# Four-layer graph network: second layer reordered, odd-entry passes spread, the first four heads' key products in column halves

## The chip, the cores and the metric

One Trainium2 chip, all 8 of its cores. Each core runs the same program on one of the 8 batch entries. The metric is the device time in microseconds (us) of the slowest core. Engines: TensorE (PE in the profile, its weight loads PEld), VectorE (DVE), ScalarE (ACT), GpSimd (POOL), SyncE (SP).

## The reference

Four graph layers follow each other on `x` (8 x 1024 x 64) with one adjacency matrix `adj` (1024 x 1024, some rows dense, most sparse). Each takes `h = max(layernorm(x), 0)` and adds its result to `x`. The change lies in the second layer and in the beginning of the third:

```python
# second layer, v = h with row 0 replaced
for _ in range(3):
    effects = adj @ v
    v = relu([v, effects] @ W1.T + b1) @ W2.T + b2
# third layer, for each of 8 heads (HID 128)
hh = h @ Wh[head]
s = (hh @ hh.T) * adj            # zero entries count as -1e16
out_head = softmax(s, axis=2) @ hh + bh[head]
# leaky_relu of the joined heads, then the same layer once more with W_out
```

The first layer (hypergraph attention) and the fourth (normalised adjacency product) are not touched.

## The kernel before

A core holds its entry in SBUF: 1024 nodes in 8 tiles of 128, `xs`, `hn` (the normalised rows, later the values of a step), `adjT` (the adjacency matrix, fp32, tile by tile) and `hT`/`hidT`, feature-major forms with two node halves above each other. PSUM has 8 banks of 512 columns. There is no scheduler: for each engine a function lists its instructions in the order in which it works them off, and semaphores, written by hand, tie the engines together. So a wait holds up everything that is listed behind it on the same engine.

**Second layer** (`v_` semaphores). Its three steps are chained. In a step TensorE makes the rows `v @ w_sum` in `rows_in[a]` (`in_rows`, L1078) and the own term in `hid_in[a]` (L1118) for the two column halves a = 0, 1. VectorE copies the rows into `hn` (`v_out`, L1211 and L1214, one half of the tiles at a time, semaphore `v`). TensorE then adds `adj @ v` to `hid_in` (`neighbour_sum`, L1103), part 0 from tiles 0 to 3 and part 1 from tiles 4 to 7, and ScalarE turns the sum into `hidT` with Relu (L1176). Beside this VectorE prepares the third layer. For each tile of `adjT` it finds by a reduction which columns of a group of 16 rows have an entry (`neighbours`, L1202), makes a 0/1 mask `anyb` of it, TensorE counts positions from it with products with a triangular matrix (L1126, L1129, in bank 3, after the own terms of step 1), VectorE masks them (`pos`, L1225), and `choose` compares them with 1 to 31 (or 35) to make the selection matrices `Sel` (L1232). ScalarE makes a mask `adjM` from `adjT` (L1169).

**Third layer, beginning** (`q_` semaphores; TensorE's list starts behind L1262). `distances` (L1274) gathers mask entries by `Sel` for the octets of groups, 8 blocks in all, four before the heads' key products and four after. Between them the normalised rows of each half, `hn`, which VectorE makes from the result of the last step (`half_statistics`, `half_normalised`), are turned (`half_turned`, L188) and copied by ScalarE into `hT` (`half_ready`, L270). `unread` (L184) issues products whose result nobody reads. Then, per head:

```python
for h in range(HEADS):
    if h >= 4:
        eng.wait_ge(q_["y_s"] if h % 2 == 0 else q_["y_v"], (h - 4) // 2 + 1)
    nc.tensor.matmul(bank[4 + h % 4], Gbd[:, h, :], hT[:, :], start=True, stop=True)
```

(L1295). `Gbd` holds a head's `Wh @ Wh.T` twice on the diagonal, so the product is the head's keys. Each goes to a bank of 4 to 7 and is copied to `Y`, even heads by ScalarE (L1455), odd heads by VectorE (L1521); heads 4 to 7 wait for the bank. ScalarE also splits `hn` into three bf16 pieces `p1`, `p2`, `p3` with VectorE's differences between (`split1`, `rest`, `split2`, `split3`; L1449, L1508, L1451, L1517), and both copy the four banks of `distances` into `far` (`far_out`, L1445 and L1513). ScalarE loads the table for Exp ahead of the `hT` copies (the preload between `half_rooted` and `half_ready`, shown by the profile at L1440).

`gathered(u)`, u = 0 to 15 (L1328), multiplies the three pieces with `Sel`, 12 products each; banks 0 to 5 are used in turn, so from u = 6 on each waits for the copy of u - 6 into `Xc`, made by ScalarE for even u (L1464) and by VectorE for odd u (L1545). `neighbours_turned` (L1340), `scores` and the softmax loop follow.

`other_entries` (L277) is VectorE's check, one pass over each of the 8 tiles of `adjT`, whether it holds entries other than 0 and 1; it counts them in `odd_n`. It has to be done for tiles 0 to 3 before ScalarE, for all before VectorE, overwrites `adjT` with `Xc`. Before, passes 0 to 3 follow VectorE's four `Y` copies, pass 4 comes next, and 5 to 7 behind `far_out(3)`.

## Time and profile before

| | |
|---|---|
| median of 3 runs | 246.15 us (245.56 to 246.46) |
| span of the profiled execution, core 6 (slowest) | 244.9 us |
| spans of the 8 cores | 241.5 to 244.9 us |
| busy: TensorE, VectorE, ScalarE | 220.9, 166.8, 115.5 us |
| mean granted TensorE clock, die 0 and die 1 | 0.982 and 0.980 |
| DMA | 14.22 MB, none issued by the parts that change |

The span runs from the first to the last instruction of a core in one profiled execution; the runs were timed apart from it. Times in the timelines are us from the span's start. Overlapping instructions of TensorE are pipelined, and their ends are modelled: where one row follows another without idle time, the distance of two starts is the better duration. A matmul in fp32 shows as two records.

### The profile page before, as it was taken

How to read it: one execution, taken by the hardware profiler on the slowest of the kernel's cores; microseconds unless marked ns; L12 is line 12 of the kernel's file. 1: busy time of each engine (PE TensorE's matmuls, PEld its weight loads, DVE VectorE, ACT ScalarE, POOL GpSimd, SP SyncE). 2: the span in 40 equal slices, each digit the busy share in tenths (PEclk: the TensorE clock that was granted, in tenths of full speed). 3: DMA queues.
4: the chain of work that ended last, by engine and by line, in shares of the span. 5: the costliest groups of instructions: out<-in, count | busy, mean ns of one | idle time of the engine just before them, and what ended most of it. 6: DMA issues, size and time to landing. Idle time of an engine off the chain costs nothing.

```text
span 244.9 us, 6726 instructions; the slowest of 8 cores (241.5 to 244.9 us)
## 1 busy us (share of the span) xinstructions
PE 220.9 (90%) x2468; PEld 154.3 (63%) x2469; DVE 166.8 (68%) x429; ACT 115.5 (47%) x309; POOL 33.9 (14%) x64
## 2 busy tenths in 40 slices
PE   7969999999868989998998999999899977999981
PEld 7855545778758656765597877777743343677530
DVE  3575858869645999355997577988557568747532
ACT  2521262344234670517343389999566437555100
POOL 5330415866307000000000000000000000000000
PEclk9988779999999999999999999999999999999997
DMA  5999200000000980000000000000059500000001
GB/s 125 285 329 350 92 4 3 5 3 0 3 1 0 171 174 3 0 3 1 4 3 3 3 0 3 3 3 0 3 187 282 219 1 0 3 0 3 0 1 52
DMA packets 2053, 14.22 MB, mean 58 GB/s; under 512 B 224, under 2 KB 224, under 8 KB 736
## 3 DMA queue, kind: packets, MB, share of 16 engines
q1 hardware_dynamic: 1872, 11.64, 15.0%
q0 software_dynamic: 144, 2.10, 4.6%
q8 instruction: 22, 0.36, 0.6%
q14 instruction: 15, 0.12, 0.2%
HBM read 15.57 MB, written 0.26 MB: 65 GB/s over the span
## 4 chain that ended last, share of the span: by engine, by line
PE 43%; DVE 14%; issue 8%; ACT 3%; DVEq 0%; ACTq 0%
PE ps L1103 6%; DVE OT L1202 4%; PE ps L1678 3%; PE ps L1730 3%; PE ps L1375 3%; PE ps L1687 3%; PE ps L283 3%; PE ps L1388 3%; PE ps L1358 3%; PE ps L1328 3%; PE ps L1719 3%; DVE picks L1880 2%; PE ps L184 2%; PE ps L1710 2%; DVE OT L277 2%
## 5 line engine op out<-in xcount | busy, mean ns | idle before, releaser
L184 PE MATMUL ps<-ones 128*128 128x128 f32 x176 | 27.3, 305 | 2.3 <-POOL ones L454 1.6
L184 PEld LDWEIGHTS ps<-ones 128*128 128x128 f32 x176 | 24.7, 217 | 4.4 <-issue 4.3
L1478 ACT ACTIVATE adjM<-ps,nmax 128x128 f32<-128x128 f32 x64 | 22.6, 376 | 0.0
L1103 PE MATMUL ps<-adjT,hn 128*64 128x256 f32 x192 | 21.6, 381 | 0.0
L1103 PEld LDWEIGHTS ps<-adjT,hn 128*64 128x64 f32 x192 | 13.4, 137 | 7.2 <-issue 0.7
L490 POOL TENSOR_TENSOR dd<-dd,beta 128x640 f32<-128x640 f32 x8 | 10.9, 1370 | 22.4 <-DVE beta L941 13.6
L1478 ACT ACTIVATION_READ_ACCUMULATOR adjM<-ps,nmax 128x1 f32 x64 | 13.9, 218 | 0.0
L1866 DVE SCALAR_TENSOR_TENSOR picks<-picks 128x512 f32<-128x512 f32 x16 | 10.0, 687 | 5.0 <-ACT picks L1808 3.6
L1808 ACT ACTIVATE picks<-ps,w_s 128x512 f32<-128x512 f32 x16 | 9.9, 691 | 6.4 <-PE ps L1687 4.4
L1375 PE MATMUL ps<-ident,adjM 128*128 128x128 f32 x64 | 10.1, 280 | 2.9 <-DVE adjM L1561 2.9
L1561 DVE TENSOR_TENSOR adjM<-adjM,rz 128x512 f32<-128x512 f32 x16 | 11.1, 692 | 1.7
L1553 DVE TENSOR_REDUCE nmax<-ps 128x4 f32<-128x512 f32 x16 | 10.9, 687 | 1.8 <-PE ps L1364 1.8
L1328 PE MATMUL ps<-picks,p 128*64 128x248 bf16 (+1 forms) x192 | 11.2, 273 | 0.7 <-DVE adjT L1545 0.7
L497 POOL TENSOR_TENSOR ee<-ee,wgt 128x640 f32<-128x640 f32 x8 | 11.1, 1396 | 4.4 <-DVE ee L935 3.8
L1819 ACT ACTIVATE picks<-picks,ntop 128x1024 f32<-128x1024 f32 x8 | 9.2, 1146 | 4.5 <-DVE ntop L1884 4.4
L1487 ACT ACTIVATE adjM<-ps 128x512 f32<-128x512 f32 x16 | 9.6, 600 | 3.4 <-PE ps L1375 3.4
L1328 PEld LDWEIGHTS ps<-picks,p 128*64 128x64 bf16 x192 | 10.2, 110 | 1.3 <-issue 1.3
L1880 DVE CUSTOM_DVE_ANT_0 picks<-ps,adj 128x1024 f32<-128x1024 f32 x8 | 9.8, 1225 | 1.2 <-DVE tick L1878 0.5
L1719 PE MATMUL ps<-ident,picks 128*128 128x128 f32 x64 | 8.6, 278 | 2.2 <-DVE picks L1889 1.3
L599 PEld LDWEIGHTS ps<-G,sel 64*128 64x128 bf16 x240 | 7.5, 94 | 4.4 <-issue 4.2
L1719 PEld LDWEIGHTS ps<-ident,picks 128*128 128x128 f32 x64 | 6.9, 141 | 5.4 <-issue 5.2
L1169 ACT ACTIVATE adjM<-adjT,far_col 128x512 bf16<-128x512 f32 x16 | 10.1, 710 | 0.0
(329 smaller groups left out, 473.2 us busy)
## 6 DMA issues: line engine op xcount, KB each, us to landing
adjT<-adj_t SPq DMA_DIRECT2D x8, 1024.0 KB, 13.7
adj<-adj_n POOLq DMA_DIRECT2D x1, 2048.0 KB, 15.2
w_s<-w SPq DMA_DIRECT2D x1, 1701.0 KB, 22.0
w_s<-w SPq DMA_DIRECT2D x1, 704.5 KB, 8.1
w_s<-w SPq DMA_DIRECT2D x1, 257.0 KB, 3.3
xs<-x SPq DMA_DIRECT2D x1, 256.0 KB, 2.8
out<-adj SPq DMA_DIRECT2D x1, 256.0 KB, 2.9
```

The costliest lines, as they stand in the source:

```text
L184: nc.tensor.matmul(bank[b][:, 0:P], ones[:, :], ones[:, :], start=True, stop=True)
L490: nc.gpsimd.tensor_tensor(dd[:, t % RING, :, :], dd[:, t % RING, :, :], beta[:, t, :].unsqueeze(2).to_broadcast([P, SLOTS, F]), ALU.mult)\
L497: nc.gpsimd.tensor_tensor(ee[:, t, :, :], ee[:, t, :, :], wgt[:, t, :].unsqueeze(2).to_broadcast([P, SLOTS, F]), ALU.mult)\
L1103: mm = nc.tensor.matmul(hid_in[a][half(par), :], hn[:, q, :], adjT[:, q, at:at + HALF // 2], start=False, stop=q == T - 1, skip_group_chec ...
L1169: nc.scalar.activation(adjM[:, q, par * HALF:(par + 1) * HALF] .rearrange("p (b t r) -> p b t r", t=TT, b=BLOCKS), rows.rearrange("p (t b ...
L1328: mm = nc.tensor.matmul(bank[u % 6][half(par), 0:8 * cap], part[:, q, :], Sel[:, g0, 0:cap, :], start=q == q0 and j == 0, stop=q == q1 - 1 ...
L1375: mm = nc.tensor.transpose(bank[4 + par][:, i * P:(i + 1) * P], Pb[:, s % 2, par, i, :], ident[:, :])
L1478: nc.scalar.activation(Pb[:, s % 2, par, i, :], bank[2 * (s % 2) + par][:, i * COLS:(i + 1) * COLS], ACT.Exp, bias=top_g[:, s, par, i:i + ...
L1553: nc.vector.tensor_reduce(top_g[:, s, par, :], bank[2 * (s % 2) + par].rearrange("p (b c) -> p b c", b=WIDE), X, ALU.max, negate=True).the ...
L1561: nc.vector.tensor_tensor(Pb[:, s % 2, par, :, :], Pb[:, s % 2, par, :, :], rz[:, s, par, :].unsqueeze(2).to_broadcast([P, WIDE, COLS]), A ...
L1719: mm = nc.tensor.transpose(bank[4 + j // 4][:, j % 4 * P:(j % 4 + 1) * P], Po[:, t % 2, j * P:(j + 1) * P], ident[:, :])
L1880: nc.vector.tensor_tensor_reduce(U[:, t % 2, :], ps[:, b:b + 2, :].rearrange("p a n -> p (a n)"), adj16[:, t, :], 1.0, -3.0e38, ALU.mult, ...
```

## The change

- TensorE's position products become a function `positions()` and are called in step 1 between part 0 and part 1 of the neighbour sum, not ahead of both.
- VectorE: the two copies of `v_out(1)` stand behind seven of the eight `neighbours` reductions. The addition of `b2_row` to `xs` and odd-entry pass 0 stand between `anyb` and `pos`. `v_out(2)` stands behind 15 selections, not 31. Pass 1 stands at the end of the second layer, pass 2 behind the normalised rows, passes 3 to 5 behind `Y` copies 1, 3 and 5, passes 6 and 7 behind `far_out(3)`.
- TensorE: the first four heads' key products are made in two column halves. The first head's first half is issued between the two turns of `hn`. Five `unread` products become two. The turned rows stand in banks 3 and 2, not 6 and 7.
- ScalarE: the table load stands behind the four `Y` copies; `p1` is made ahead of `far_out(0)`.

```diff
                 for step in range(MAX_STEPS):
...
-                    if step == 1:
-
-                        eng.wait_ge(v_["anyb"], 1)
...
-                        mm.then_inc(v_["pos"], 1)
                     if step < MAX_STEPS - 1:
                         for part in range(2):
+                            if step == 1 and part == 1:
+                                positions()
                             eng.wait_ge(v_["v"], 2 * step + part + 1)
...
                 v_out(0)
-                for q in range(T):
+                for q in range(T - 1):
                     neighbours(q)
+                v_out(1)
+                neighbours(T - 1)
                 eng.wait_ge(v_["any_"], T)
                 nc.vector.tensor_scalar(anyb[:, :, :], anyf[:, :, :], 0.0, None, ALU.is_gt).then_inc(v_["anyb"], 1)
-                v_out(1)
+                nc.vector.tensor_tensor(xs[:, :, :], xs[:, :, :], w["b2_row"].unsqueeze(1).to_broadcast([P, T, F]),
+                                        ALU.add).then_inc(v_["base"], 1)
+                other_entries(eng, odd, 0, v_["odd_n"])
                 eng.wait_ge(v_["anyb"], 1)
                 eng.wait_ge(v_["pos"], 1)
...
-                choose(range(CAP), 0)
+                choose(range(CAP // 2), 0)
                 v_out(2)
+                choose(range(CAP // 2, CAP), 0)
                 choose(range(CAP, CAP_LAST), SPLIT)
-                nc.vector.tensor_tensor(xs[:, :, :], xs[:, :, :], w["b2_row"].unsqueeze(1).to_broadcast([P, T, F]),
-                                        ALU.add).then_inc(v_["base"], 1)
+                other_entries(eng, odd, 1, v_["odd_n"])
                 eng.wait_ge(v_["base"], 1)
...
+        TURN_BANKS = (3, 2)
...
-                for i in range(2):
-                    half_turned(eng, m2_, i, 6 + i, hn)
-                    unread(2 + i, 5)
+
+                def transformed(h, i):
+                    return nc.tensor.matmul(bank[4 + h % 4][:, half_columns(i)], Gbd[:, h, :], hT[:, half_columns(i)],
+                                            start=True, stop=True)
+                half_turned(eng, m2_, 0, TURN_BANKS[0], hn)
+                unread(2, 5)
+                eng.wait_ge(v_["g_out"], 2)
+                eng.wait_ge(m2_["added"], 2)
+                eng.wait_ge(m2_["ready"], 1)
+                transformed(0, 0)
+                half_turned(eng, m2_, 1, TURN_BANKS[1], hn)
+                for h in range(1, 4):
+                    transformed(h, 0)
                 eng.wait_ge(m2_["ready"], 2)
-                eng.wait_ge(v_["g_out"], 2)
-                for h in range(HEADS):
-                    if h >= 4:
-                        eng.wait_ge(q_["y_s"] if h % 2 == 0 else q_["y_v"], (h - 4) // 2 + 1)
+                for h in range(4):
+                    transformed(h, 1).then_inc(q_["y"], 1)
+                for h in range(4, HEADS):
+                    eng.wait_ge(q_["y_s"] if h % 2 == 0 else q_["y_v"], (h - 4) // 2 + 1)
...
                 for i in range(2):
                     half_rooted(eng, m2_, i)
-                nc.scalar.preload_act_table(ACT.Exp)
...
                 for i in range(2):
-                    half_ready(eng, m2_, i, 6 + i, hT)
+                    half_ready(eng, m2_, i, TURN_BANKS[i], hT)
+                nc.scalar.activation(p1[:, :, :], hn[:, :, :], ACT.Copy).then_inc(q_["split1"], 1)
                 far_out(0)
-                nc.scalar.activation(p1[:, :, :], hn[:, :, :], ACT.Copy).then_inc(q_["split1"], 1)
...
+                nc.scalar.preload_act_table(ACT.Exp)
                 far_out(2)
...
                     half_normalised(eng, m2_, i, xs, hn)
+                other_entries(eng, odd, 2, v_["odd_n"])
...
                     nc.vector.tensor_copy(dst, src).then_inc(q_["y_v"], 1)
-                    other_entries(eng, odd, h // 2, q_["odd_n"])
-                other_entries(eng, odd, T // 2, q_["odd_n"])
+                    if h < 7:
+                        other_entries(eng, odd, 3 + h // 2, v_["odd_n"])
                 far_out(3)
-                for q in range(T // 2 + 1, T):
-                    other_entries(eng, odd, q, q_["odd_n"])
+                for q in range(6, T):
+                    other_entries(eng, odd, q, v_["odd_n"])
```

How the instructions stand on the engines. TensorE, heads' key products, before (L188 turns `hn`, L184 is `unread`, L1295 the key products, L1274 `distances`):

```order
L188 MATMUL ps<-ident,hn 128x128 x2
L184 MATMUL ps<-ones 128x128 x2
L188 MATMUL ps<-ident,hn 128x128 x2
L184 MATMUL ps<-ones 128x128 x3
L1295 MATMUL ps<-hT,Gbd 128x512 x8
L1274 MATMUL ps<-picks,adjM 32x62 x24
```

and after the change (L1297 are the half products, L1313 the whole ones, L1282 `distances`):

```order
L188 MATMUL ps<-ident,hn 128x128 x2
L184 MATMUL ps<-ones 128x128 x2
L1297 MATMUL ps<-hT,Gbd 128x256
L188 MATMUL ps<-ident,hn 128x128 x2
L1297 MATMUL ps<-hT,Gbd 128x256 x7
L1313 MATMUL ps<-hT,Gbd 128x512 x4
L1282 MATMUL ps<-picks,adjM 32x62 x24
```

One half product now stands between the turns, seven behind them, and the three `unread` products are gone.

VectorE, second layer, before (`OT` at L1202 is the output of the reductions, `picks` holds `Sel`):

```order
L1202 TENSOR_REDUCE OT<-adjT 128x64 x8
L1221 TENSOR_SCALAR anyb<-OT 128x512
L1214 TENSOR_TENSOR hn<-ps,b_row 128x256 x2
L1225 TENSOR_TENSOR pos<-ps,anyb 128x512
L1232 TENSOR_SCALAR picks<-pos 128x64x8 x31
L1214 TENSOR_TENSOR hn<-ps,b_row 128x256 x2
L1232 TENSOR_SCALAR picks<-pos 128x16x8 x4
L1237 TENSOR_TENSOR xs<-xs,w_s 128x512
```

and after the change (L277 is a pass for odd entries):

```order
L1205 TENSOR_REDUCE OT<-adjT 128x64 x7
L1217 TENSOR_TENSOR hn<-ps,b_row 128x256 x2
L1205 TENSOR_REDUCE OT<-adjT 128x64
L1226 TENSOR_SCALAR anyb<-OT 128x512
L1227 TENSOR_TENSOR xs<-xs,w_s 128x512
L277 SCALAR_TENSOR_TENSOR OT,odd_n<-adjT 128x1024
L1232 TENSOR_TENSOR pos<-ps,anyb 128x512
L1239 TENSOR_SCALAR picks<-pos 128x64x8 x15
L1217 TENSOR_TENSOR hn<-ps,b_row 128x256 x2
L1239 TENSOR_SCALAR picks<-pos 128x64x8 x16
L1239 TENSOR_SCALAR picks<-pos 128x16x8 x4
L277 SCALAR_TENSOR_TENSOR OT,odd_n<-adjT 128x1024
```

The copies into `hn` moved ahead of the eighth reduction and of sixteen selections, and two passes came in.

## Rows read from the trace of the kernel before

**Rows 1.** The page, busy us of each engine, share of the span, instructions.
```profile
PE 220.9 (90%) x2468; PEld 154.3 (63%) x2469; DVE 166.8 (68%) x429; ACT 115.5 (47%) x309; POOL 33.9 (14%) x64
```

**Rows 2.** The comparison of the cores: span, mean granted clock.
```profile
core 6: 244.9 us, clock 0.973
```

**Rows 3.** Timeline of TensorE (start us, us, instruction, idle and releaser), step 1.
```profile
88.58 0.60 PE L1118 MATMUL ps<-hidT,w 128*128 128x256 f32 x2
90.17 0.22 PE L1126 MATMUL ps<-anyb,tri 128*128 128x128 bf16 x1 [0.98 <-DVE anyb L1221]
...
90.59 7.13 PE L1103 MATMUL ps<-adjT,hn 128*64 128x256 f32 x64
```

**Rows 4.** Timeline of VectorE, second layer.
```profile
80.18 9.09 DVE L1202 TENSOR_REDUCE OT<-adjT 128x64 f32<-128x1024 f32 x8
...
89.72 0.75 DVE L1214 TENSOR_TENSOR hn<-ps,b_row 128x256 f32<-128x256 f32 x2
90.77 0.69 DVE L1225 TENSOR_TENSOR pos<-ps,anyb 128x512 bf16<-128x512 f32 x1 [0.30 <-PE ps L1129]
91.57 6.36 DVE L1232 TENSOR_SCALAR picks<-pos 128x512 bf16<-128x512 bf16 x31
98.54 0.42 DVE L1214 TENSOR_TENSOR hn<-ps,b_row 128x256 f32<-128x256 f32 x1 [0.61 <-PE ps L1078]
...
105.76 0.42 DVE L236 TENSOR_TENSOR xs<-xs,ps 128x256 f32<-128x256 f32 x1 [4.91 <-PE ps L1078]
```

**Rows 5.** Timeline of TensorE, the heads' key products to the gatherings.
```profile
112.18 0.41 PE L188 MATMUL ps<-ident,hn 128*128 128x128 f32 x2 [0.88 <-DVE hn L259]
...
113.39 7.11 PE L1295 MATMUL ps<-hT,Gbd 128*128 128x512 f32 x16
120.42 1.91 PE L1274 MATMUL ps<-picks,adjM 128*32 128x62 bf16 x115
122.83 0.41 PE L1274 MATMUL ps<-picks,adjM 128*32 128x62 bf16 x13 [0.50 <-issue]
...
129.49 0.91 PE L1328 MATMUL ps<-picks,p 128*64 128x280 bf16 x12 [0.71 <-DVE adjT L1545]
```

**Rows 6.** Timeline of ScalarE, the same stretch.
```profile
110.86 0.30 ACT L247 ACTIVATE ln_std<-ln_two,eps_col 128x4 f32<-128x4 f32 x1 [2.57 <-DVE ln_two L243]
111.18 1.28 ACT L1440 ACT_TABLE_LOAD   x1
112.47 0.66 ACT L270 ACTIVATE hT<-ps 128x256 f32<-128x256 f32 x2
...
115.56 0.58 ACT L1455 ACTIVATE Y<-ps 128x512 f32<-128x512 f32 x1
...
121.67 0.60 ACT L1445 ACTIVATE far<-ps 128x512 bf16<-128x512 f32 x1 [1.34 <-PE ps L1274]
```

**Rows 7.** Timeline of VectorE, the same stretch.
```profile
114.24 0.69 DVE L1508 TENSOR_TENSOR zT<-hn,p 128x512 f32<-128x512 f32 x1 [2.20 <-ACT p L1449]
...
118.11 0.69 DVE L1521 COPY Y<-ps 128x512 f32<-128x512 f32 x1
118.71 1.22 DVE L277 SCALAR_TENSOR_TENSOR OT<-adjT 128x1024 bf16<-128x1024 f32 x1
...
128.77 1.05 DVE L1545 COPY adjT<-ps 128x248 f32<-128x248 f32 x2 [0.17 <-DVE OT L277]
```

**Rows 8.** Timeline of TensorE on core 0, the eighth gathering.
```profile
126.28 0.91 PE L1328 MATMUL ps<-picks,p 128*64 128x280 bf16 x12 [1.26 <-DVE adjT L1545]
```

**Rows 9.** Chain in order of time; then groups by line of TensorE's weight loads.
```profile
98.80 0.44 PE ps L1078 x4
...
L1078 PEld LDWEIGHTS ps<-w,hidT 128*128 128x128 f32 x16 | 2.3, 191 | 0.9 <-issue 0.8
```

**Rows 10.** Windows: busy us and instructions, then granted clock, DMA share, GB/s.
```profile
70.00:73.50 3.50, 2.00 (x17) 1.64 (x15) 1.30 (x7) 0.65 (x1) 0.00 (x0) 1.00 0.01 2
...
28.00:32.00 4.00, 4.00 (x15) 0.73 (x16) 3.45 (x10) 0.83 (x1) 2.47 (x2) 0.50 0.00 0
```

More of the change, by code:

```diff
@@ L1073, in gnn_stack @@
         v_ = sems("l1", "w12_p squares iv hid hid_out vnat v b12 w12_out any_ anyb pos posm "
-                        "mask far chosen rep zero g_sq g_out base root dinv dinv_p dinv_s")
+                        "mask far chosen rep zero g_sq g_out base root dinv dinv_p dinv_s odd_n")
         def in_rows(src, weight, a):
@@ L1105, in neighbour_sum, with positions @@
                     return mm
+                def positions():
+                    eng.wait_ge(v_["anyb"], 1)
+                    eng.wait_ge(v_["far"], 2)
+                    eng.wait_ge(v_["g_out"], 2)
+                    for q0, q1 in SETS:
+                        nc.tensor.matmul(bank[3][:, q0 * GROUPS:q1 * GROUPS], tri[:, :], anyb[:, q0:q1, :],
+                                         start=q0 == 0, stop=False, skip_group_check=True)
+                        for back in range(1, q1 - q0):
+                            mm = nc.tensor.matmul(bank[3][:, (q0 + back) * GROUPS:q1 * GROUPS], ones16[:, :],
+                                                  anyb[:, q0:q1 - back, :], start=False,
+                                                  stop=q1 == T and back == q1 - q0 - 1, skip_group_check=True)
+                    mm.then_inc(v_["pos"], 1)
                 for step in range(MAX_STEPS):
@@ L1119, in _ @@
                                          start=True, stop=False, skip_group_check=True)
-                    if step == 1:
-                        eng.wait_ge(v_["anyb"], 1)
-                        eng.wait_ge(v_["far"], 2)
-                        eng.wait_ge(v_["g_out"], 2)
-                        for q0, q1 in SETS:
-                            nc.tensor.matmul(bank[3][:, q0 * GROUPS:q1 * GROUPS], tri[:, :], anyb[:, q0:q1, :],
-                                             start=q0 == 0, stop=False, skip_group_check=True)
-                            for back in range(1, q1 - q0):
-                                mm = nc.tensor.matmul(bank[3][:, (q0 + back) * GROUPS:q1 * GROUPS], ones16[:, :],
-                                                      anyb[:, q0:q1 - back, :], start=False,
-                                                      stop=q1 == T and back == q1 - q0 - 1, skip_group_check=True)
-                        mm.then_inc(v_["pos"], 1)
                     if step < MAX_STEPS - 1:
                         for part in range(2):
+                            if step == 1 and part == 1:
+                                positions()
                             eng.wait_ge(v_["v"], 2 * step + part + 1)
@@ L1259, in gnn_stack @@
         q_ = sems("heads", "split1 rest split2 split3 y y_s y_v gathered xc_s xc_v far_p far_s far_v vt vt_s vt_v "
-                           "scores top weights inverse normal turned turned_out values ot_v own odd_n")
+                           "scores top weights inverse normal turned turned_out values ot_v own")
         with ExitStack():
@@ L1458, in _ @@
                 nc.scalar.activation(dinvT[:, :], bank[5], ACT.Copy).then_inc(v_["dinv_s"], 1)
-                eng.wait_ge(q_["odd_n"], T // 2)
+                eng.wait_ge(v_["odd_n"], T // 2)
                 for o in range(OCTS):
@@ L1521, in _ @@
                     nc.vector.tensor_copy(dst, src).then_inc(q_["y_v"], 1)
-                    other_entries(eng, odd, h // 2, q_["odd_n"])
-                other_entries(eng, odd, T // 2, q_["odd_n"])
+                    if h < 7:
+                        other_entries(eng, odd, 3 + h // 2, v_["odd_n"])
                 far_out(3)
-                for q in range(T // 2 + 1, T):
-                    other_entries(eng, odd, q, q_["odd_n"])
-                eng.wait_ge(q_["odd_n"], T)
+                for q in range(6, T):
+                    other_entries(eng, odd, q, v_["odd_n"])
+                eng.wait_ge(v_["odd_n"], T)
                 def checked():
```

2 lines of the change are left out of this document (1 added, 1 removed).

## The prediction

> **What bounds the kernel now.** I read the shares by engine first. TensorE is busy 90% of the span, VectorE 68% and ScalarE 47% [rows 1]. So what is worth having is a stretch in which TensorE stands still, or a filler product that gives way to real work. The comparison of the cores says which core to follow: core 6 is the slowest with 244.9 us [rows 2]. That is the span of the profiled execution; the median of the runs is 246.15, so 1.25 us lie around the span. I take off what the trace of core 6 gives and count from the median. About 0.5% of it, 1.2 us, is what a measurement of this kernel can tell from no change.
>
> The timeline of TensorE then shows three pauses in the region that the change touches.
>
> First: in the second layer's second step TensorE ends its own-term product at 88.58 + 0.60 = 89.18 and stands until 90.17, 0.98 of it for `anyb` [rows 3]. The timeline of VectorE shows why: eight reductions of 9.09 us in all, begun at 80.18, then `anyb`, and only then the two copies that fill `hn` with the step's values (89.72, 0.75 for both) [rows 4].
>
> Second: the turning of the second half's rows begins at 112.18 after a pause of 0.88 and the first head's product at 113.39 [rows 5]. The timeline of ScalarE shows a table load of 1.28 us at 111.18, in front of the copies that make `hT`; the first half had been turned before it, so its copy at 112.47 waited for the load alone [rows 6].
>
> Third: at 129.49 the eighth gathering waits 0.71 for VectorE's first copy of the gathered rows, which begins at 128.77 [rows 5, 7]. VectorE comes so late because it works off passes for odd entries at 1.22 us each [rows 7]. Core 0, which has no pause of 0.50 at 122.83 as core 6 has, waits 1.26 at this place [rows 5, 8]. The two pauses of core 6 come to 1.21, nearly the same sum: a wait for VectorE swallows whatever TensorE loses ahead of it.
>
> **Part 1: values ahead of the eighth reduction, positions between the halves.** No instruction is added here; the order changes. One reduction is 9.09 / 8 = 1.14 us, so seven end at 80.18 + 7.95 = 88.2. The first copy of `v_out(1)` then runs to 88.6. The second waits for the second half's rows, which TensorE makes just ahead of its product of 88.58, and ends near 89.4. TensorE wants the first half only, at 89.18: it is there. The first half of the sum is 7.13 / 2 = 3.6 us, ends near 92.7, and `anyb` is ready at 91.0: the eighth reduction ends near 90.5, and 89.72 - 89.27 = 0.45 is what `anyb` took before [rows 4]. The eight small products of `positions()`, 90.59 - 90.17 = 0.42 us, cost the same in either place. The pause goes: **1.0 us** (89.18 to 90.17).
>
> What is late next: `pos` now follows a product at about 93.1 and starts at 93.2, not 90.77 [rows 4]. One selection is 6.36 / 31 = 0.205 us. Fifteen of them end at 93.2 + 0.8 + 3.1 = 97.1; the rows for `v_out(2)` come at 98.54 - 1.0 = 97.5, so 0.4 us remain. The sixteen others, the four short ones (some 0.5) and one pass of 1.2 end near 98.8 + 3.3 + 0.5 + 1.2 = 103.8, and the next rows come at 105.76 - 1.0 = 104.8 [rows 4]. The addition of `b2_row` and the first pass (0.7 and 1.2) fill VectorE while it waits for `pos`, 91.0 to 92.9. All three moved passes so far are covered, by 0.2 to 1.0 us; without that cover each costs 1.2.
>
> **Part 2: key products in halves.** The table load is behind the four copies of `Y`. ScalarE's second root ends at 110.86 + 0.30 = 111.16; the first half's copy is half of 0.66 [rows 6], so 111.5; TensorE follows a copy by 113.39 - 113.13 = 0.26 [rows 5, 6], so the first half product runs from 111.75. Eight whole products take 120.42 - 113.39 = 7.03, 0.88 each; I take 0.44 for a half. It ends at 112.2, when the second half's rows are turned anyway (112.18). It replaces idle time, and the five filler products behind the turns become two. The seven other halves run from 112.6 to 112.6 + 3.1 = 115.7; before, four heads were done at 113.39 + 3.52 = 116.9. That is 1.2 us on TensorE.
>
> A whole 1.2 can't be kept. The fifth head needs bank 4 emptied by ScalarE, whose first `Y` copy started at 115.56 [rows 6] behind `p1`, `rest`, `p2`. `p1` now precedes the copy of `far`, which I price at one copy's stride, 0.5, less 0.1 for a second turn begun a little late: the `Y` copy starts near 115.1, ends near 115.7 and releases TensorE near 115.9. That is 0.9 to 1.0 earlier than 116.9. The eighth head needs VectorE's second `Y` copy, 118.11 before, now 0.4 earlier, 117.7 to 118.4, seen by TensorE at 118.6; by TensorE's own pace it would start at 115.95 + 3 x 0.88 = 118.6. Both agree: the heads end at 119.5 instead of 120.42, **0.9 us**. The bounds are 0.4 (only VectorE's chain counts) and 1.2 (TensorE alone).
>
> The weight loads speak for the 0.44. A load of 128 columns takes 191 ns, yet two fp32 products of 128 columns, with four loads, pass in 0.44 us in the chain [rows 9], and a half product here has two loads in 0.44. The Trainium skill, "TensorE: Matmul & The Clock Gate", Part 3 ("What overlaps and what doesn't"), states that a weight load overlaps with running matmuls only when the row group differs. By that rule the halved products, which all use the full rows, would show every load, and Part 2 would be worth nothing; the rows show four such loads inside 0.44 us, so the trace does not agree.
>
> The table load is still 1.28 us. The last even head ends near 118.6 and its copy near 119.3, the load near 120.6; what follows it, the third copy of `far`, was released at 121.67 before [rows 6] and is at 120.8 now. Covered, by 0.2; if not, the gathering that uses it comes 1.4 us later still, so I cost the load at nothing.
>
> **Part 3: passes spread.** Three of the eight passes go ahead of the heads: two in Part 1, the third into VectorE's wait of 2.20 us ahead of 114.24 [rows 7], which holds 1.2. Three follow `Y` copies as before (strides of 1.7), two stay behind `far_out(3)`. VectorE's last `Y` copy ends near 121.9, `far` waits for TensorE until 122.4 and ends at 123.1, two passes end at 125.4 and the first gathered copy starts at 125.6. The eighth gathering begins at 129.49 - 0.71 - 0.9 = 127.9 (Part 1 left out on all sides). The wait is gone with 2 us to spare. It is worth 0.71 where TensorE paused at 122.83 and 1.26 where it did not [rows 5, 8]; a maximum over eight cores takes either, so **1.0 us**. From there to the scores TensorE has no wait in the trace and the chain moves as one.
>
> **Sum.** 1.0 + 0.9 + 1.0 = 2.9 us. 246.15 - 2.9 = **243.25 us**, a span near 242.0. With the bounds: smallest 0.9 + 0.4 + 0.7 = 2.0, largest 1.1 + 1.2 + 1.3 = 3.6, so 242.55 to 244.15.
>
> **Rivals.**
>
> A, *the gain is eaten by new pauses*. The pause of 0.50 at 122.83 has no releaser [rows 5]; TensorE reaches this run of short products earlier. If it is pushed by the same amount and shows on every core once the wait behind it is gone, or if `pos` comes over 0.4 late and the values with it, 0.5 to 1.3 us of 2.9 go: about 244.2. For it: the pause is on core 6 and not on core 0. Against it: it is short.
>
> B, *the weight loads show*. Eight more loads of 0.19 are 1.5 us; 0.2 of it hides in the idle time before the second turn and 0.3 in front of the bank's release, so 1.0 us of Part 2 is lost and it is worth nothing: 244.15. Against it stand the four loads in 0.44 [rows 9]. (It is the way that the skill's rule, named above, would have it go.)
>
> C, *TensorE's clock falls*, the slower side. Filler products are taken away where TensorE pauses. At 28 to 32 us core 6 was granted 0.50, which is 1.2 GHz, for 4 us of full work, after a start with pauses [rows 10]. If that happens behind 112 us, each us of work there costs one more. It decides from 2.9 us of work on; the heads alone are 6 us, giving 246.15 - 2.9 + 6 = 249.3. Against it: from 70 to 73.5 TensorE was busy 2.00 of 3.5 us and the grant stayed 1.00 [rows 10], and the pause at 112 gets shorter.
>
> D, *nothing is gained*: the time saved meets a wait further on that the trace hides now, such as the copies and maxima that start the softmax, and comes back to within 1.2 us of 246.15, say 245.6. Against it: those waits are for TensorE's own output and move with it.
>
> **Chances.** The forecast 0.72, A 0.12, B 0.03, D 0.09, C 0.04. Forecast, A and B are faster by more than 0.5%: 0.87. D is within it: 0.09. C is slower: 0.04. The range takes the bounds of the sum, the spread of the runs (about 0.5 us each way) and A: 242.1 to 244.8.
>
> **What would show it.** Right: the first product of the second step's sum starts near 89.1 with no wait for `anyb`; a half product stands at about 110.7 in the new time, ahead of the second turn; the fifth head starts about 1.9 us earlier than before; no wait of TensorE for VectorE ahead of the eighth gathering; VectorE's gathered copy precedes it by 2 us. Wrong: a wait for `v_out(2)` in step 2, half products at a stride above 0.5, a grant of 0.50 after 110 us, the table load ending after the products that `far` waits for, or a pause without a releaser of more than 0.5 us in the distances.

## The result, and the profile after

The changed kernel takes 243.51 us (median of 5 runs) against 246.28 us for the kernel before beside it. The ratio is 0.9891, with a 95% interval of 0.9868 to 0.9913. It is 1.1% faster, 2.1 to 3.3 us of 246. The forecast was 243.25 us, with a range of 242.1 to 244.8. One of the five runs took 259.53 us while one die ran at a lower clock; it and its like are left out of this ratio and of all below.

The page and the comparison of the cores of the changed kernel; core 4 is now the slowest, by the clock that it was granted early in the run:

```profile
PE 220.3 (91%) x2470; PEld 154.4 (64%) x2471; DVE 167.4 (69%) x429; ACT 115.3 (48%) x309; POOL 33.9 (14%) x64
...
PEclk9988779999999999999999999999999999999997
```

```profile
core 0: 241.2 us, clock 0.982
...
core 4: 242.0 us, clock 0.972
```

The shares hardly moved [rows 1]: TensorE's work is the same but for three filler products, 220.3 us of it for 220.9. The span went from 244.9 [rows 2] to 242.0. Since the slowest core is another one, and cores begin this stretch up to 3.7 us apart, I measure the stretch itself: from the start of VectorE's second copy of `v_out(0)`, the last instruction ahead of everything that changed, to the start of TensorE's first product of `scores`, the first one behind it. I call this **copy-to-scores**. Before it is 59.04 us on core 6 (79.84 to 138.88) and 59.04 to 59.15 on all eight. After it is 56.10 on core 4 (79.88 to 135.98), 56.10 or 56.11 on five cores, 56.37 on two and 56.66 on core 0. From there to the end of the span the program takes 105.7 to 106.2 us in both kernels, so nothing was given back or gained later. Below, "the mark" is the start of that second copy.

TensorE's timeline on core 4:

```profile
88.62 0.60 PE L1132 MATMUL ps<-hidT,w 128*128 128x256 f32 x2
89.15 3.67 PE L1103 MATMUL ps<-adjT,hn 128*64 128x256 f32 x32
92.76 0.23 PE L1113 MATMUL ps<-anyb,tri 128*128 128x128 bf16 x1
...
93.20 3.67 PE L1103 MATMUL ps<-adjT,hn 128*64 128x256 f32 x32
...
110.65 0.67 PE L1297 MATMUL ps<-hT,Gbd 128*128 128x256 f32 x2 [0.20 <-ACT hT L270]
111.26 0.41 PE L188 MATMUL ps<-ident,hn 128*128 128x128 f32 x2
111.51 3.19 PE L1297 MATMUL ps<-hT,Gbd 128*128 128x256 f32 x14
114.82 3.75 PE L1313 MATMUL ps<-hT,Gbd 128*128 128x512 f32 x8
118.50 1.85 PE L1282 MATMUL ps<-picks,adjM 128*32 128x62 bf16 x112
120.81 0.42 PE L1282 MATMUL ps<-picks,adjM 128*32 128x62 bf16 x16 [0.46 <-issue]
...
122.09 5.41 PE L1346 MATMUL ps<-picks,p 128*64 128x248 bf16 x96
```

The rows that answer to [rows 3]: the own-term product at 88.62 runs straight into part 0 of the sum at 89.15, with no idle time. The positions stand at 92.76 and part 1 at 93.20. The rows that answer to [rows 5]: the first half product stands at 110.65, ahead of the second turn at 111.26, and waited 0.20 for `hT`. The seven others end when the whole heads begin at 114.82; the distances begin at 118.50. They stop for 0.46 us without a releaser at 120.81. The gatherings from 122.09 on run through all eight sets, 96 records, without the wait for VectorE.

VectorE's timeline on core 4, against [rows 4] and [rows 7]:

```profile
80.22 7.97 DVE L1205 TENSOR_REDUCE OT<-adjT 128x64 f32<-128x1024 f32 x7
88.11 0.41 DVE L1217 TENSOR_TENSOR hn<-ps,b_row 128x256 f32<-128x256 f32 x1
88.96 0.42 DVE L1217 TENSOR_TENSOR hn<-ps,b_row 128x256 f32<-128x256 f32 x1 [0.44 <-PE ps L1078]
...
93.38 0.69 DVE L1232 TENSOR_TENSOR pos<-ps,anyb 128x512 bf16<-128x512 f32 x1 [0.58 <-PE ps L1116]
...
97.69 0.42 DVE L1217 TENSOR_TENSOR hn<-ps,b_row 128x256 f32<-128x256 f32 x1 [0.40 <-PE ps L1078]
...
102.55 1.22 DVE L277 SCALAR_TENSOR_TENSOR OT<-adjT 128x1024 bf16<-128x1024 f32 x1
...
104.91 0.42 DVE L236 TENSOR_TENSOR xs<-xs,ps 128x256 f32<-128x256 f32 x1 [1.13 <-PE ps L1078]
...
111.03 1.22 DVE L277 SCALAR_TENSOR_TENSOR OT<-adjT 128x1024 bf16<-128x1024 f32 x1
...
112.77 0.69 DVE L1527 TENSOR_TENSOR zT<-hn,p 128x512 f32<-128x512 f32 x1 [0.52 <-ACT p L1465]
...
116.64 0.69 DVE L1540 COPY Y<-ps 128x512 f32<-128x512 f32 x1
...
121.37 0.69 DVE L1532 CAST far<-ps 128x512 bf16<-128x512 f32 x1 [0.55 <-PE ps L1282]
...
124.52 1.12 DVE L1564 COPY adjT<-ps 128x248 f32<-128x248 f32 x2 [0.17 <-DVE OT L277]
```

Seven reductions, the two copies at 88.11 and 88.96, then `pos` at 93.38. `v_out(2)` at 97.69 still waited 0.40 for TensorE, so the fifteen selections ahead of it don't hold it. The second pass ends 1.1 us before the next layer's rows come (104.91). The third pass, at 111.03, leaves 0.52 of the wait of 2.20. The first gathered copy starts at 124.52. The eighth gathering that needs it comes 4.7 us after the gatherings' start, near 126.8; as TensorE follows this copy's start by 0.7 us [rows 5, 7], VectorE has about 1.5 us to spare.

ScalarE's timeline on core 4, against [rows 6]:

```profile
110.14 0.36 ACT L270 ACTIVATE hT<-ps 128x256 f32<-128x256 f32 x1
...
112.05 0.62 ACT L1465 ACTIVATE p<-hn 128x512 bf16<-128x512 f32 x1
...
114.10 1.06 ACT L1472 ACTIVATE Y<-ps 128x512 f32<-128x512 f32 x2
...
118.40 1.28 ACT L1473 ACT_TABLE_LOAD   x1
119.75 0.60 ACT L1462 ACTIVATE far<-ps 128x512 bf16<-128x512 f32 x1
```

The first `hT` copy follows the root at once. The `Y` copies start at 114.10 and the table load stands at 118.40, and the copy of `far` behind it, at 119.75, starts as the load ends. It is not waited for.

### The profile page after: what moved, and what is told of

It reads as the page before. It is cut to its first block, busy times and chain, and to the rows that moved or that the text cites. A ratio compares the mean times of both kernels' runs of the same rounds, so it can differ in the third digit from the quotient of the medians.

```text
span 242.0 us, 6732 instructions; the slowest of 8 cores (238.1 to 242.0 us)
## 1 busy us (share of the span) xinstructions
PE 220.3 (91%) x2470; PEld 154.4 (64%) x2471; DVE 167.4 (69%) x429; ACT 115.3 (48%) x309; POOL 33.9 (14%) x64
## 4 chain that ended last, share of the span: by engine, by line
PE 53%; DVE 7%; issue 5%; ACT 2%; DVEq 0%; ACTq 0%
PE ps L1103 9%; PE ps L1346 4%; PE ps L1697 4%; PE ps L1749 3%; PE ps L1393 3%; PE ps L1706 3%; PE ps L283 3%; PE ps L1406 3%; PE ps L1376 3%; PE ps L1738 3%; DVE picks L1899 2%; PE ps L184 2%; PE ps L1729 2%; PE ps L1078 2%; PE ps L1313 2%
## 5 line engine op out<-in xcount | busy, mean ns | idle before, releaser
L184 PE MATMUL ps<-ones 128*128 128x128 f32 x170 | 26.5, 306 | 2.3 <-POOL ones L454 1.6
L184 PEld LDWEIGHTS ps<-ones 128*128 128x128 f32 x170 | 24.0, 217 | 4.4 <-issue 4.3
```

The lines of the kernel that those rows point to most:

```text
L184: nc.tensor.matmul(bank[b][:, 0:P], ones[:, :], ones[:, :], start=True, stop=True)
```

## The experiments

All were timed or profiled beside the kernel before. Where five rounds were run, the table has the ratio to that kernel; all give copy-to-scores on eight cores, which settles tenths that the times can't. Each core is profiled once per kernel.

| kernel | ratio (interval) | copy-to-scores, us | pause in the distances, us |
|---|---|---|---|
| before | 1 | 59.04 to 59.15 | 0 to 0.50 |
| order alone | 0.9963 (0.9946 to 0.9980) | 58.15 | 0 to 0.49 |
| heads alone | 0.9977 (0.9961 to 0.9993) | 58.50 to 58.60 | 0.43 to 0.74 |
| passes alone | 0.9944 (0.9925 to 0.9962) | 57.52 to 58.15 | 0 to 0.48 |
| change with passes back | 0.9942 (0.9924 to 0.9960) | 57.61 | 0.42 to 0.99 |
| change with whole heads | 0.9893 (0.9872 to 0.9914) | 56.40 to 56.64 | none, or 0.2 on one core |
| the change | 0.9891 (0.9868 to 0.9913) | 56.10 to 56.66 | 0.43 to 0.98 |
| block of distances for the filler | 0.9835 (0.9812 to 0.9858) | 54.99 to 55.54 | none behind the heads; 0.19 and 0.52 in the moved block on two cores |
| the same, instructions shifted | 0.9855 (0.9833 to 0.9877) | 54.99 to 55.03 | none |

**Order alone.** In the kernel before, `positions()` between the parts, `v_out(1)` behind seven reductions, `v_out(2)` behind 15 selections, and the addition ahead of `pos`; everything else as before.

```diff
+                            if step == 1 and part == 1:
+                                positions()
...
+                for q in range(T - 1):
+                    neighbours(q)
+                v_out(1)
+                neighbours(T - 1)
```

> The kernel before with the second layer's new order alone: values ahead of the eighth reduction, positions between the two parts of the sum, the second values behind 15 selections; the passes for odd entries and the heads stay as before. Theory (each part of the gain is the pause it removes): TensorE's wait of 0.98 us for anyb goes, 0.9 us are gained, 245.4 us; counted from the second copy of v_out(0) to the first scores product (59.04 us before, 56.10 with the whole change) 58.15. Rival (the positions between the parts only move the wait): selections come late, step 2 waits for its values, and less than 0.4 us is gained, 245.9 or more.

Copy-to-scores is 58.15 or 58.16 on every core: 0.89 gained, as the theory said. The wait of 0.98 is gone, and what follows the own-term product starts 1.07 us sooner behind it (0.52 for 1.59). Of that 0.18 is lost again, as the positions and the sum, now cut in two around them, take 7.66 us from start to end where they took 7.48. Step 2 begins 16.92 us after the mark in the place of 17.81.

**Heads alone.** The halves, the banks, the load behind the `Y` copies, `p1` ahead of `far`.

```diff
-                nc.scalar.preload_act_table(ACT.Exp)
...
+                transformed(0, 0)
+                half_turned(eng, m2_, 1, TURN_BANKS[1], hn)
```

> The kernel before with the heads' part alone: first four heads in column halves, table load behind the Y copies, p1 ahead of far. Theory (VectorE's passes behind the Y copies set the end of this stretch): TensorE ends the heads 1.1 us earlier, but VectorE's copies of Y come only 0.6 earlier, so the eighth gathering starts 0.6 earlier and waits longer, 1.2 us on a core with the pause in the distances; 245.6 us, copy-to-scores 58.4. Rival (the parts add up): 1.07 us gained, 245.2 us, copy-to-scores 57.97.

The distances start 1.0 us earlier (39.58 after the mark, 40.58 before), but the scores only 0.54. TensorE and VectorE on core 0:

```profile
118.52 1.89 PE L1278 MATMUL ps<-picks,adjM 128*32 128x62 bf16 x112
120.83 0.42 PE L1278 MATMUL ps<-picks,adjM 128*32 128x62 bf16 x16 [0.43 <-issue]
...
128.04 0.91 PE L1342 MATMUL ps<-picks,p 128*64 128x280 bf16 x12 [1.24 <-DVE adjT L1559]
```

```profile
127.32 1.05 DVE L1559 COPY adjT<-ps 128x248 f32<-128x248 f32 x2 [0.17 <-DVE OT L277]
```

The whole of the difference sits in two waits: 0.43 in the distances and 1.24 at the eighth gathering for the copy that VectorE begins at 127.32. Before, core 0 had 1.26 at this place and none in the distances [rows 8]. VectorE's copy begins 48.39 us after the mark where it began at 48.93, the same 0.54 as the scores. VectorE decides, as the theory said. All eight cores now pause in the distances, with the wait for VectorE still behind them: the faster heads bring the pause, not the wait's end.

**Passes alone.** The passes spread, in the kernel before with its order and its heads.

```diff
                     half_normalised(eng, m2_, i, xs, hn)
+                other_entries(eng, odd, 2, v_["odd_n"])
...
+                    if h < 7:
+                        other_entries(eng, odd, 3 + h // 2, v_["odd_n"])
```

> The kernel before with the passes for odd entries spread alone (0 and 1 at the end of the second layer, 2 behind the normalised rows, 3 to 5 behind Y copies, 6 and 7 last). Theory: the wait before the eighth gathering (0.71 us with the pause in the distances, 1.26 without) goes and nothing else moves; 0.7 to 1.2 us gained, 245.0 to 245.5 us, copy-to-scores 57.8 to 58.3. Rival (pass 2 ahead of the differences delays the splits and the Y copies behind them): less than 0.4 us gained.

57.52 to 57.62 on the six cores without a pause and 57.80 and 58.15 on those with 0.20 and 0.48: 1.5 us gained without a pause, more than the 1.26 at most that I took from the wait, and below the 57.8 to 58.3 that I expected. The length that the trace gives for the wait understates what its end is worth, by 0.19 us: the stretch from the gatherings' start to the scores went from 15.34 without the pause to 13.89, 1.45 less. Where the 0.19 lies stays open; the ends of TensorE's products are modelled. The rival is refuted by VectorE's own rows, in which the third pass ends long before `p1` releases the difference at 112.94:

```profile
110.66 1.22 DVE L277 SCALAR_TENSOR_TENSOR OT<-adjT 128x1024 bf16<-128x1024 f32 x1
...
112.94 0.69 DVE L1516 TENSOR_TENSOR zT<-hn,p 128x512 f32<-128x512 f32 x1 [1.05 <-ACT p L1456]
```

**The change with the passes back.** The other way round.

```diff
-                    if h < 7:
-                        other_entries(eng, odd, 3 + h // 2, v_["odd_n"])
+                    other_entries(eng, odd, h // 2, v_["odd_n"])
+                other_entries(eng, odd, T // 2, v_["odd_n"])
```

> The changed kernel with the passes for odd entries in their old places. Theory (interaction: faster heads only uncover VectorE): 1.4 us are lost against the changed kernel, more than the 0.98 that the passes were worth in its trace, 244.9 us, copy-to-scores 57.5, and the eighth gathering waits 1.2 us or more for VectorE. Rival (the parts add up): 0.98 us lost, 244.5 us, copy-to-scores 57.1.

57.61 on all cores, 1.51 more than 56.10, and nearer to the theory's 1.4 than to the rival's 0.98. The eighth gathering waits 0.70 to 1.25, where I expected 1.2 or more: the cores with the longer pause wait less. Cores with pauses from 0.42 to 0.99 all end at 57.61 or 57.62: while VectorE is last, the pause costs nothing, and it becomes visible only where the passes are spread.

**Whole heads.** The change with whole products and its five fillers, the load left behind.

```diff
+                for i in range(2):
+                    half_turned(eng, m2_, i, 6 + i, hn)
+                    unread(2 + i, 5)
```

> The changed kernel with whole key products for all heads, turned rows in banks 6 and 7 and the five filler products, as before; the table load stays behind the Y copies. Copy-to-scores is 56.10 us in the changed kernel, with a pause of 0.46 in the distances. Theory (the halves, not the load, carry the gain; the pause eats part of it): the first head waits for the second half of hT as before, the heads end 1.0 us later, the pause in the distances shrinks to 0 to 0.2, copy-to-scores 56.5 to 56.9. Rival (taking the load away from hT is the whole gain): 56.1 to 56.2.

The distances start 0.94 later (39.56 for 38.62) but no pause stands in them, so copy-to-scores is 56.40 to 56.44 on seven cores, just under the 56.5 that I expected; on core 2, with 56.64, the run of 128 records takes 0.2 us longer. The halves are worth 0.33 us net of the pause. In the times the two can't be told apart, 0.9893 and 0.9891. This is the part of the change that pays least.

**The load back.** The change with the table load ahead of the `hT` copies.

```diff
+                nc.scalar.preload_act_table(ACT.Exp)
...
-                nc.scalar.preload_act_table(ACT.Exp)
                 far_out(2)
```

> The changed kernel with the table load ahead of the two hT copies again. Theory (the first half product is listed ahead of the second turn, so the load now holds up both): first half product 1.3 us later, the second turn behind it, heads end 1.2 to 1.3 later, copy-to-scores 57.0 to 57.4, which is worse than whole products with the load behind. Rival (TensorE makes up for it with the seven other halves): 0.3 later or less, 56.4.

TensorE waits 1.61 us for `hT`, and copy-to-scores is 57.39 to 57.95, at the least 1.3 over the change and 1.0 over whole heads. The distances start 1.3 us later, as expected; what exceeds the 57.4 that I expected at most is the pause behind them, 0.43 to 1.00, which I had left out. ScalarE on core 1:

```profile
108.81 1.28 ACT L1458 ACT_TABLE_LOAD   x1
110.11 0.38 ACT L270 ACTIVATE hT<-ps 128x256 f32<-128x256 f32 x1
```

The copy starts the moment the load ends. In the new list a product stands ahead of the second turn, so the same 1.28 us that the second half's arithmetic hid in part before now hold up the turn itself. The halves need the load moved.

**The pause.** It has no releaser, so something that no semaphore shows holds TensorE. Two cores of the changed kernel differ in it most. Core 4 pauses 0.46 (its rows are above). Core 0:

```profile
117.35 1.89 PE L1282 MATMUL ps<-picks,adjM 128*32 128x62 bf16 x112
120.21 0.42 PE L1282 MATMUL ps<-picks,adjM 128*32 128x62 bf16 x16 [0.98 <-issue]
```

The view of the DMA queues over 4 us around it, in forty slices of 0.1 us, for core 4 from 117 and for core 0 from 116 (queue q8 carries instructions; 0.02 MB is one transfer; q14 carries instructions too, 0.01 MB at a time, and on core 4 shows one at 115.3):

```profile
GB/s 0 0 0 0 0 0 0 0 0 0 0 0 0 0 164 0 0 0 0 0 0 0 0 0 0 0 0 0 0 0 0 0 0 0 0 0 0 0 0 0
...
q8 instruction: 1, 0.02, 1.5%
```

```profile
GB/s 0 0 0 0 0 0 0 0 0 0 0 0 0 0 0 0 0 0 0 164 0 0 0 0 0 0 0 0 0 0 0 0 0 0 0 0 0 0 0 0
...
q8 instruction: 1, 0.02, 1.4%
```

On core 4 a transfer on q8 is shown in the slice that begins at 118.4, where the distances begin; TensorE resumes at 120.81, 2.4 us later. On core 0 the slice begins at 117.9, 0.6 after the distances began at 117.35; TensorE resumes at 120.21, 2.3 later. Over all eight cores of the changed kernel it resumes 2.3 to 2.7 us after the slice's start. Cores 6 and 7, with 2.7, pause 0.72 although their transfer stands where core 4's does. So the pause grows with both, how late the transfer stands and how long after it TensorE resumes. The other kernels show the same; in the kernel before TensorE resumes up to 3.0 us after the slice's start. Each row holds eight cores unless it says which:

| kernel | q8 transfer's slice against the start of the distances behind the heads, us | pause there, us |
|---|---|---|
| block of distances for the filler | 2.8 to 7.5 ahead | none |
| change with whole heads | 1.0 to 1.1 ahead | none, or 0.2 |
| before | 0.2 to 0.6 ahead | 0 to 0.50 |
| heads alone | 0 to 0.2 ahead | 0.43 to 0.74 |
| the change, cores 1 to 7 | 0 to 0.1 ahead | 0.43 to 0.72 |
| the change, core 0 | 0.6 behind | 0.98 |

To test this I moved the count of instructions ahead of the stretch, and left the stretch alone:

```diff
                 back(3)
-                unread(6, 2)
+                unread(1, 2)
+                for _ in range(56):
+                    nc.tensor.matmul(bank[2][0:32, 0:62], tri[:, 0:32], tri[:, 0:62], start=True, stop=True)
```

> The changed kernel with other filler products at the end of the first layer: one of 128 columns instead of six, and 56 short bf16 ones, which adds 92 instructions to TensorE's list long before the stretch (weight load and product counted each) and no work in it. Theory (the pause in the distances is the fetch of a block of TensorE's instructions, which falls where the count of instructions puts it): the block's transfer starts earlier against the stretch, the pause leaves the distances or vanishes; copy-to-scores 55.6 to 55.7 if it vanishes, on every core. Rival (the pause belongs to the distances, a bank or the engine): it stays at the same product, 0.46, 56.10.

No core pauses, and copy-to-scores is 55.46 to 55.52 on all eight, down from 56.10. The distances of core 1 are now one run of 128 records:

```profile
115.74 2.10 PE L1284 MATMUL ps<-picks,adjM 128*32 128x62 bf16 x128
```

On q8 no transfer is shown from 8.3 us ahead of the distances to 1.4 us behind their start, on any core. The next one, 1.4 to 1.6 us behind the start, is followed by no pause; I take it to bring instructions that are wanted only behind the distances, which no row shows. The pause was the supply of instructions. What sets the moment at which a transfer starts stays open.

The expectation says that the edit adds no work in the stretch. It adds some ahead of it, at the end of the first layer. Core 1 of the change, then of this kernel:

```profile
66.99 1.50 PE L184 MATMUL ps<-ones 128*128 128x128 f32 x12
69.93 0.46 PE L1088 MATMUL ps<-w_s 128*128 128x128 f32 x2 [1.43 <-PEq L104]
```

```profile
67.62 1.76 PE L722 MATMUL ps<-tri 128*32 128x62 bf16 x56
70.82 0.46 PE L1090 MATMUL ps<-w_s 128*128 128x128 f32 x2 [1.43 <-PEq L104]
```

From the last product of the first layer that somebody reads, at 66.86 and 67.17, to the first of the second layer it is 3.07 us in the change and 3.65 here, and the same within 0.01 on every core. The 56 short products cost 0.57 us more than the five that they replace, ahead of the mark, where copy-to-scores does not see it. That is about what the missing pause gives back on the five cores that stood at 56.10 (0.6), so this edit is a test and no gain.

**Far first.** The kernel of the last test with `far_out(0)` ahead of `p1` again.

```diff
-                nc.scalar.activation(p1[:, :, :], hn[:, :, :], ACT.Copy).then_inc(q_["split1"], 1)
                 far_out(0)
+                nc.scalar.activation(p1[:, :, :], hn[:, :, :], ACT.Copy).then_inc(q_["split1"], 1)
```

> The kernel with the 92 instructions more (copy-to-scores 55.48 us on every core, no pause), with the copy of far ahead of p1 again, as before the change. Theory (ScalarE's chain of splits releases the bank for the fifth head): the first Y copy comes 0.47 later, the whole heads start and end 0.4 to 0.5 later, copy-to-scores 55.9 to 56.0. Rival (TensorE's own pace sets the heads): 55.5 to 55.6.

55.96 to 56.00, 0.49 more. TensorE shows the wait at the fifth head:

```profile
112.56 3.75 PE L1315 MATMUL ps<-hT,Gbd 128*128 128x512 f32 x8 [0.61 <-ACT Y L1474]
```

So the swap of two lines in ScalarE's list is worth half a microsecond: without it TensorE waits 0.61 for the first `Y` copy, and half of what the halves gain (0.95 without the pause, 56.43 to 55.48) is lost again.

**Quarters.** Each half product in two.

```diff
                 def transformed(h, i):
-                    return nc.tensor.matmul(bank[4 + h % 4][:, half_columns(i)], Gbd[:, h, :], hT[:, half_columns(i)],
-                                            start=True, stop=True)
+                    for c in (2 * i, 2 * i + 1):
+                        cols = slice(c * P, (c + 1) * P)
+                        mm = nc.tensor.matmul(bank[4 + h % 4][:, cols], Gbd[:, h, :], hT[:, cols], start=True, stop=True)
+                    return mm
```

> The changed kernel with each half product of the first four heads cut into two of 128 columns, so sixteen weight loads more in fp32 records. Theory (loads of 128 columns go beside the running products, as in the rows of the step's own products): the records between the second turn and the whole heads take as long as before, 3.1 to 3.3 us, and copy-to-scores stays within 0.5 of 56.10, what moves it being the pause in the distances. Rival (the Trainium skill's rule that a load overlaps only with products of another row group): the pieces add 16 x 0.19 = 3.0 us.

On core 1, TensorE's timeline, then the group of its weight loads:

```profile
109.02 3.29 PE L1299 MATMUL ps<-hT,Gbd 128*128 128x128 f32 x28
...
L1299 PEld LDWEIGHTS ps<-hT,Gbd 128*128 128x128 f32 x32 | 3.7, 192 | 0.3 <-issue 0.3
```

Twenty-eight records take 3.29 us where fourteen took 3.19, and from their start to that of the whole heads it is 3.31 in both, as the fifth head comes behind ScalarE's first `Y` copy, with 0.12 us idle ahead of it in the change. So fourteen loads more cost 0.12 us at the most. A load lasts 192 ns, but 32 of them make only 3.7 us of busy time: they overlap one another. Priced by that, 0.12 us each, fourteen would still add 1.6 us if they did not run beside the products. The Trainium skill, "TensorE: Matmul & The Clock Gate", Part 3 ("What overlaps and what doesn't"), states that a weight load overlaps with running matmuls only when the row group differs; this case's rows do not agree, for loads of 128 columns ahead of fp32 products of 128 and 256 columns.

The distances still start 38.62 after the mark. Copy-to-scores is 56.25 to 56.80, 0.15 over the change at the least, and that is a longer pause (0.59 to 1.15). The pause also moved: it stands behind 96 of the 128 records on all eight cores, where the change has it behind 112. That is sixteen records, so 32 instructions, sooner, and 32 is what the edit adds ahead. The pause keeps its place in the count of instructions and not its place in the work, which is a second sign that it belongs to the supply.

**A block for the filler.** The rows that TensorE fills with `unread` can hold the fifth block of distances.

```diff
-        TURN_BANKS = (3, 2)
+        TURN_BANKS = (3, 7)
...
-                unread(2, 5)
+                distances(OCTS)
...
-                for h in range(1, 4):
+                for h in range(1, 3):
                     transformed(h, 0)
                 eng.wait_ge(m2_["ready"], 2)
-                for h in range(4):
+                for h in range(3):
                     transformed(h, 1).then_inc(q_["y"], 1)
+                transformed(3, 0)
+                transformed(3, 1).then_inc(q_["y"], 1)
```

> The changed kernel with the fifth block of distances in the place of the two filler products ahead of the first half product (0.5 us of real work for 0.6 of filler), the second half's turned rows in bank 7, and the fourth head's halves last. Theory: one block less behind the heads, 0.5 us gained, and the pause in the distances shrinks because TensorE's instructions are fetched in time; copy-to-scores 55.2 to 55.6, 242.9 us. Rival (the pause grows by what is taken from the stretch ahead of it, as the distances wait for their instructions and not for time on the engine): 55.9 to 56.1, nothing gained.

54.99 to 55.01 on six cores, 55.22 and 55.54 on two: 1.1 us less than the change, 0.6 of it from the pause and 0.5 from the block, better than I expected. On the two cores the pause now stands in the moved block, as on core 6:

```profile
107.69 0.41 PE L1282 MATMUL ps<-picks,adjM 128*32 128x62 bf16 x14 [0.52 <-issue]
```

Behind the heads no core pauses, and the transfer stands 2.8 us or more ahead of the distances there. The ratio of 0.9835 is the best of all, though it rests on three runs, and its interval lies apart from that of the change. It beats both kernels.

**Both together.**

> The fifth block of distances in the place of the filler (55.00 us copy-to-scores on six cores, 55.22 and 55.54 on two with a pause) together with the 92 instructions more at the end of the first layer. Theory: the pause is gone on all cores, copy-to-scores 55.0 everywhere, time 0.3 us or so below the block alone, about 241.9 us. Rival (the shift puts another block's fetch in a place where it shows): over 55.1 on several cores, or the same 55.0 and a longer rest of the program, no gain in the time.

55.0 on all eight cores, as the theory said. TensorE's timeline on core 5 shows the block at 110.28 ahead of the first half product, and the three other blocks in one run:

```profile
110.28 0.65 PE L1284 MATMUL ps<-picks,adjM 128*32 128x62 bf16 x32
110.99 0.67 PE L1299 MATMUL ps<-hT,Gbd 128*128 128x256 f32 x2
...
118.85 1.63 PE L1284 MATMUL ps<-picks,adjM 128*32 128x62 bf16 x96
```

In time the expectation missed: 242.41 us, not 241.9, and 0.9855 (0.9833 to 0.9877) is no better than 0.9835. The difference of 0.0020 is 0.5 us, within intervals that overlap, and the 56 short products account for as much: on every core they add the 0.57 us at the end of the first layer that the shift alone showed, and the pauses that they take away stood on two cores only.

## Why the prediction was right, and where a term was off

**The first pause.** Right. The wait for `anyb` is gone, `v_out(1)` came in time (88.11 against 88.2 forecast) and `v_out(2)` kept 0.40 us (0.4 forecast). The term was 1.0 and measures 0.89: the positions and the cut sum take 0.18 longer, where I had them cost the same in either place.

**The second.** The mechanism was right. The half product stands at 110.65 (110.7 forecast), the distances start 1.07 us earlier (40.58 to 38.62 after the mark, less the 0.89), where I had 0.9. The chain of ScalarE gained more than I took: the `Y` copy starts 0.6 earlier in its own terms (115.56 - 0.89 + 0.04 = 114.71, against 114.10), where I had 0.4. That p1's place decides is shown by "far first". That the load must go is shown by "the load back". The bound "by TensorE alone", 1.2, is reached but for the 0.12 between the seventh half's end (114.70) and the fifth head (114.82).

**The third.** The wait is gone. VectorE's copy starts 2.3 us ahead of the eighth gathering, as forecast, but 0.7 of that passes before TensorE can follow, so 1.5 us are to spare and not 2. Copy-to-scores less the first two terms gives 0.98 where I had 1.0, but these are two things that cancel. Spreading the passes is worth 1.5 us, as both experiments say, more than the length that the trace gives for the wait. And the pause in the distances, now exposed, takes 0.43 to 0.46 on five cores, 0.72 on two and 0.98 on core 0. That the term came out is luck.

**Rival A** was half right, and I gave it 0.12 as if it excluded the forecast. A pause without a releaser stands on all eight cores of the changed kernel, and on three it is above 0.5 us, which I had named as a sign of being wrong. I had dismissed it because it is short. Two things were missed. The faster heads themselves bring it to every core ("heads alone": 0.43 to 0.74), because the transfer of instructions then stands later against the distances. And before, the wait for VectorE hid it; the change removes that wait. The step that failed is in Part 3: the pause was costed inside the 1.0 as a choice between 0.71 and 1.26, and not followed to its cause. **B** is refuted by "quarters". **C**: core 4 was granted 1.00 from 108 to 200 us, and the page shows 9 tenths or more in every slice from the seventh to the last but one. **D**: the rest behind the scores is the same to 0.3 us.

The sum of the parts alone, 0.89 + 0.54 + 1.5 (order, heads, passes), is 2.93, and the whole is 2.94. That is luck too: without the pause the whole is 55.48, 3.56 less, because heads and passes help each other. The heads' part alone is worth 0.54, since VectorE is last. With the passes spread I did not run the kernel without that part; "passes alone" on the cores without a pause, less the 0.89 of the order, gives an estimate of 56.63, so the heads' part is worth about 1.15 without the pause in the change and 0.53 with it. Of this the halves are 0.95 (56.43 to 55.48) and 0.33 (56.43 to 56.10), both measured; the rest, 0.2, is the moved load and `p1` with whole products.

## What to carry to other kernels

A wait on one engine can hide a pause ahead of it on the waiting engine. Before removing the wait, list these pauses, those without a releaser as well, and ask what each costs once nothing covers it. Work that nobody waits for belongs where its engine waits anyway, not behind the copies that others need; and a filler product is an empty slot for real work, as the block of distances shows. Splitting an operation to start it earlier helps only if everything listed ahead of it, here a table load, is out of its way. A test that is meant to add no work has to be timed where it adds its instructions too: copy-to-scores could not see the 0.57 us of the short products.

## What the runs showed of the hardware

A pause of TensorE in a run of short products, 0.2 to 1.15 us, with no semaphore behind it, was the fetch of its instructions. It went away on all eight cores when 92 instructions were added 48 us earlier. When 32 were added just ahead of it, it came 32 instructions sooner and grew by some 0.15. On the eight cores of the changed kernel TensorE resumed 2.3 to 2.7 us after the start of the slice that shows the transfer. Where products are dense and take under 20 ns each (112 records in 1.85 us), the count of instructions ahead of the stretch is a quantity to look at.

Cutting seven fp32 products of 256 columns, fourteen records, into products of 128 cost 0.12 us at the most, with fourteen weight loads more.

Fifty-six short products (32 columns of weights, 62 columns each) in the place of five fp32 products of 128 columns made a stretch that ends the first layer 0.57 us longer, on all eight cores.
